# Attention bias rows: ScalarE's absolute value ahead of its bias copy

### What is the reference?

```python
disp = (qg[None, :, None, :] - pos.reshape(B * G, 1, n, 2)) * 0.5
bias = grid_sample(rpe_b, disp[..., ::-1]).reshape(B * nH, H * W, n)
attn = jax.nn.softmax(attn + bias, axis=2)
```

### What was edited?

In ScalarE's program, within a key row, the absolute value of the slot of row ky+2 now stands ahead of the copy of row ky-1's bias; both used to follow the row copy in the other order. No operation is added or removed, and the other engines' programs are as they were.

```diff
                     for ky in range(KH):
                         copy_rows(g, ky)
+                        if ky + 2 < KH and not (g and ky + 2 < SLOTS):
+                            distance(g, ky + 2)
                         if ky:
                             copy_bias(g, ky - 1)
-                        if ky + 2 < KH and not (g and ky + 2 < SLOTS):
-                            distance(g, ky + 2)
                         if g == 0 and ky % 2 and ky < 8:
                             sampling_step(ky // 2)
```

### What did one profiled run look like?

The page is one execution under the profiler, slowest core; times in us unless marked ns, Lnnn a source line. Parts: engine busy times, 40 slices in busy tenths (PEclk is TensorE's granted clock), DMA queues, the critical chain, the costliest instruction groups (busy, mean ns, idle before and its releaser), DMA issues. The chain is left out here.

```text
span 5633.4 us, 121959 instructions
## 1 busy us (share of the span) xinstructions
PE 4552.0 (81%) x43590; PEld 3503.3 (62%) x43590; DVE 4011.0 (71%) x7822; ACT 3297.4 (59%) x5832; POOL 2883.6 (51%) x2155
## 2 busy tenths in 40 slices
PE   2887878787878878782456755999997999999996
PEld 1565556564646555561223322777776999999996
DVE  5777767776767677676889866999994555656664
ACT  1666656566656666562334434656653777777774
POOL 0545535454535354454335525888883444444474
PEclk9998989898989889895778877999998999999998
DMA  4000000000000000003434521011113000000357
GB/s 153 17 32 17 26 23 19 15 32 17 17 32 17 32 17 32 17 8 99 135 113 141 164 82 64 36 36 51 38 38 149 0 0 0 0 0 0 30 49 160
DMA packets 354862, 268.55 MB, mean 48 GB/s; under 512 B 285104, under 2 KB 286384, under 8 KB 348272
## 3 DMA queue, kind: packets, MB, share of 16 engines
q1 hardware_dynamic: 351440, 258.00, 16.1%
q10 hardware_dynamic: 2976, 4.59, 0.2%
HBM read 156.27 MB, written 67.11 MB: 40 GB/s over the span
## 5 line engine op out<-in xcount | busy, mean ns | idle before, releaser
L527 POOL TENSOR_TENSOR l_probs<-l_probs,l_inv 128x1024 f32<-128x1024 f32 x256 | 492.5, 1929 | 568.5 <-DVE l_inv L937 567.9
L1988 POOL TENSOR_TENSOR l_sum<-l_sum,l_prod 128x1024 f32<-128x1024 f32 x224 | 538.7, 2405 | 111.1 <-ACT l_prod L2085 92.9
L2168 DVE SCALAR_TENSOR_TENSOR l_acc<-l_xpad,l_w,l_acc 128x1024 f32<-128x1024 f32 x448 | 574.5, 1289 | 14.8 <-ACT l_acc L2069 1.3
L513 POOL TENSOR_TENSOR l_hats<-l_table,l_place 128x256 f32<-128x256 f32 x256 | 180.4, 705 | 764.6 <-PE l_upper L606 393.1
L606 PEld LDWEIGHTS l_upper<-l_rows_T,l_hats 128*64 128x64 f32 x16384 | 516.2, 142 | 86.6 <-issue 84.7
L773 ACT ACTIVATE l_probs<-l_probs,l_shift 128x256 f32<-128x256 f32 x1024 | 506.8, 496 | 103.3 <-DVE l_shift L922 101.7
L606 PE MATMUL l_upper<-l_rows_T,l_hats 128*64 128x64 f32 x16384 | 551.5, 227 | 0.0
L590 PE MATMUL l_lower<-l_hats,l_rpe 32*128 32x256 f32 x4096 | 315.5, 424 | 262.7 <-issue 119.9
L517 POOL TENSOR_TENSOR l_hats<-l_table,l_place 128x1024 f32<-128x1024 f32 x256 | 498.8, 1949 | 0.0
L898 DVE TENSOR_SCALAR l_hats<-l_hats 128x1280 f32<-128x1280 f32 x256 | 373.5, 1459 | 168.7 <-ACT l_hats L751 168.7
L922 DVE CUSTOM_DVE_ANT_0 l_probs<-l_lower,l_bias 128x256 f32<-128x256 f32 x1024 | 369.9, 418 | 59.4 <-PE l_lower L621 45.2
(11 more groups left out here) (332 smaller groups left out, 11629.8 us busy)
## 6 DMA issues: line engine op xcount, KB each, us to landing
stat_xs<-in_x SPq DMA_DIRECT2D x8, 2048.0 KB, 23.3
l_hats<-in_x SPq DMA_DIRECT2D x8, 2048.0 KB, 8.1
l_xraw<-in_x SPq DMA_DIRECT2D x8, 2048.0 KB, 8.7
after_layer<-l_xraw SPq DMA_DIRECT2D x64, 256.0 KB, 2.0
l_xblk<-after_layer SPq DMA_DIRECT2D x32, 512.0 KB, 4.9
l_xsum<-after_layer SPq DMA_DIRECT2D x32, 512.0 KB, 5.6
l_xres<-after_layer SPq DMA_DIRECT2D x32, 512.0 KB, 4.1
after_layer<-l_res SPq DMA_DIRECT2D x32, 512.0 KB, 4.0
```

Of the source, the lines that this page charges most:

```text
L527: pool.tensor_tensor(part, part, inv[:, u, cols].rearrange("c (j o) -> c j o", o=1).to_broadcast([C, 4, KEYS]), ALU.mult).then_inc(scaled_ ...
L1988: pool.tensor_tensor(part33(blk), part33(blk), rows(prod33[:, j % PRODUCTS, :]), ALU.add).then_inc(added33, 1)
L2168: last = dve.scalar_tensor_tensor(acc, src, tap, acc, op0=ALU.mult, op1=ALU.add)
```

### How fast was the old version?

| what | before |
|---|---|
| time, median of 3 runs | 5634.6 us (5632.48 to 5637.12) |
| span of the profiled execution | 5633.4 us |
| busy TensorE / VectorE / ScalarE / GpSimd | 4552.0 / 4011.0 / 3297.4 / 2883.6 us |
| ScalarE absolute value, line 751 | 256 x 1265 ns |
| ScalarE bias copy, line 764 | 256 x 597 ns |
| VectorE hat, line 898 | 256 x 1459 ns |
| GpSimd subtractions, lines 513 and 517 | 256 x 705 ns and 256 x 1949 ns |

### Did it help?

Change in run time: -0.78%.

The changed kernel takes 5592.94 us (median of 4 runs, 5585.09 to 5598.24) against 5633.54 us before (4 runs, 5624.97 to 5637.12): 40.6 us less, a ratio of 0.9922 (95% interval 0.9907 to 0.9936). The two profiled executions lie 50.0 us apart, 5633.4 and 5583.4 us of span.

What follows compares the result with a forecast made beforehand. It took a loop through four engines, 3.87 us a key row, to set the pace; about 0.5 us less on each of 208 rows, about 104 us off 5633.54, gave 5530 us, range 5480 to 5600.

Steps and rivals of the forecast that it cites:

- the expected 104: Total gain forecast in us for the key rows: 0.5 us each on 208 rows, about 104 us.
- a loop over two rows: Group 1's key rows: a loop through four engines, no single one full, takes 7.74 us for two rows, 3.87 each.
- the 1.36 us from the start of the hat to the row copy: VectorE's time from hat to row copy, 291.77 to 293.13, counted within its 3.16 us a row.
- The swap takes 1.2 us out of two rows: ScalarE's 1.86 us leave the loop, VectorE's 0.67 us bias copy stays: about 1.2 us less, 0.6 a row at best.
- the next limit is near VectorE: After the swap rows take about 3.3 us; VectorE's row copy 1.21, 0.59 and 1.36 make 3.16 us a row.
- The counter-case: Absolute value meets a slot GpSimd has not subtracted, holding bias and row copies: about 5655 us; slower by over 0.2%: 0.07.
- 208 rows depend on it: About 26 of a batch's 32 rows get their slot in the loop, 208 in all, gaining 0.5 us each.

### Why was the prediction right in direction and wrong in size?

Main cause of the measured outcome: the swap did free the key rows from ScalarE's bias copy, which made the kernel 40.6 us faster. Most of the other 63 us of the expected 104 were held by a loop that the prediction did not look for. It leads from the second matrix product of a row (along-x), which releases a slot, over GpSimd's subtraction into that slot, ScalarE's absolute value, VectorE's hat and row copy and the first matrix product (along-y) to the along-x three rows later. In it the absolute value comes so late that the hat meets the next subtraction, and those two exclude each other. With a fifth slot, which gives the subtraction a row more, the same swap is worth 92.7 us (5622.12 to 5529.40 us).

- *What bounds the rows before: a loop over two rows with ScalarE's bias copy and absolute value in it.* Right as to the loop. Rows alternated between 3.09 and 4.66 us, 7.74 us for two, and a fifth slot in that order left all but the last long row as it was. The prediction took the 1.36 us from the start of the hat to the row copy as work; the trace shows that this hat ended 0.68 us after a subtraction, so part of it was waiting.
- *The swap takes 1.2 us out of two rows; the next limit is near VectorE, about 3.3 us a row; 0.5 us on 208 rows are 104 us.* Here it failed: the next limit was another one, and so the 0.5 us a row was too much. The first group-1 stretch went from 3.87 to 3.61 us a row (10.84 us for three), and all listed rows from 936.9 to 882.0 us, 54.9 us, which is 0.26 us on each of 208. The next limit was neither VectorE's 3.16 us nor TensorE's 3.09 us a row but the loop over three rows: along-x, the slot free, 3.06 us of subtraction, absolute value, hat of 1.85 us, row copy, along-y, along-x.
- *The counter-case: the absolute value meets a slot not yet subtracted and makes rows 0.1 us longer, 5655 us.* The event came: the wait of the absolute values for GpSimd went from 40.2 to 98.5 us. Its effect did not: group 1's long rows stayed at 4.66 us and came less often, so the gain only stayed smaller. Seen and priced as a delay of ScalarE's copies, it was not followed on through the hat and the next row.
- *208 rows depend on it, at 0.5 us each.* Not shown for group 0. With the fifth slot the swap took group 1's rows from 415.9 to 346.2 us, about 0.73 us on each of the 96 counted there, and all its intervals came to about 3.09 us; group 0's went from 516.1 to 494.1 us, about 0.20 us on each of 112. That 92.7 us come near 104 is therefore in part luck: one group gained more than was expected and the other less.

How late slot and exclusion work together: in the loop of 10.84 us the exclusion stands for about 1.6 us, 0.58 us of the subtraction (2.48 instead of 1.90) and 1.04 us of the hat (1.85 instead of 0.81). By this estimate three rows would take about 9.2 us without it, no more than TensorE's three of 3.09; the late slot costs time because it brings the hat into the next subtraction. With the hat in a form that GpSimd doesn't block, four slots and the changed order, the absolute values still waited 89.3 us for the slot, and the kernel took 5519.39 us; the long rows fell from 4.66 us to between 3.62 and 3.73. That form takes 1.48 us, 0.67 more than 0.81, so three rows should take about 9.9 us, and from 292.67 to 302.58 they took 9.91. Either remedy gives back 60 to 75 us, since each breaks the same chain at another place. That run also left out the hat's clamp, so its values differ; a hat of 0.81 us that GpSimd doesn't block was not measured, so the 9.2 us stay an estimate.

The total moved by 40.6 us in the medians and 50.0 us in the two profiled executions, less than the 54.9 us of the rows. Of the 4.9 us between the last two, 3.5 lie behind the last key row: from there to the end of the kernel took 3144.9 us before and 3148.4 after. Why stays open.

### What carries over to other kernels?

When a change takes a wait out of a loop, list the loops that remain, buffer release included, each with the number of steps that it spans, and divide: the one with the most time per step sets the new pace. Work that is moved earlier on one engine may then have to wait for the producer that refills its buffer. Where VectorE and GpSimd both work from SBUF, look at when one ends relative to the other, not at mean lengths: here a hat of 0.81 us lasted up to 2.5.

### What was not expected of the hardware?

- A hat that began during a subtraction ended 0.68 or 0.69 us after the subtraction's end (297.18 to 297.86 us, 313.64 to 314.33, and all 208 such hats of the kernel before); a subtraction that met a hat went from 1.90 to 2.48 us. The accumulating form of the same operation took 1.47 to 1.49 us and blocked nothing. The Trainium skill, page "SBUF — State Buffer", section "Who interferes with whom", leaves that form out of the two-port modes, and the trace agrees.
- About 0.7 us of GpSimd work more in each row, its shorter subtraction made twice, cost 128 us in the changed order and 145 us in the order of before, in the changed order more than twice the 45 to 55 us expected of its loop. In the order of before with that addition, after TensorE had stood idle for 2.20 us, the granted clock of the next 1.70 and 3.10 us was 0.65 and 0.64, and a row's along-x matmuls took 3.07 instead of 2.08 us. In the first image's group-1 rows of before and after, where TensorE waited about 1.5 us at a time, the granted clock was 1.00.
